# E's last rows from X directly, and two loads from ScalarE's queue

**Trace summary.** One profiled execution on the slowest core, in us unless ns is written; L12 is line 12 of the kernel. 1 busy time (PEld: TensorE's weight loads), 2 busy tenths in 40 slices (PEclk: granted clock), 3 DMA queues, 4 the chain that ended last, 5 costly groups with the idle time before them and its releaser, 6 DMA issues.

```text
span 732.9 us, 24968 instructions
## 1 busy us (share of the span) xinstructions
PE 711.2 (97%) x10580; PEld 672.2 (92%) x10580; DVE 503.5 (69%) x1188; ACT 426.9 (58%) x1085; POOL 385.0 (53%) x484
## 2 busy tenths in 40 slices
PE   9999999699899999999999999999999999999996
PEld 9999998244799999999999999999999999999995
DVE  3686642663477777777777777777777777777775
ACT  2336435600366666666666766666666666666663
POOL 1400092000176666666676766767666667667663
PEclk9999999899999999999999999999999999999998
DMA  9964535254301010101010110101010110100010
GB/s 365 393 221 157 158 130 174 88 201 171 116 17 46 24 46 16 47 16 48 22 46 23 39 46 24 46 17 46 17 53 16 46 40 22 46 2 32 2 38 23
DMA packets 44240, 56.40 MB, mean 77 GB/s; under 512 B 2913, under 2 KB 36449, under 8 KB 43105
## 3 DMA queue, kind: packets, MB, share of 16 engines
q1 hardware_dynamic: 43552, 53.75, 20.7%
q10 hardware_dynamic: 576, 1.06, 0.4%
HBM read 29.63 MB, written 25.17 MB: 75 GB/s over the span
## 4 chain that ended last, share of the span: by engine, by line
PE 91%; DVE 3%; ACT 2%; DMA 2%; issue 1%; POOL 0%; SPq 0%; DVEq 0%; POOLq 0%; ACTq 0%
PE bank L716 91%; ACT bank L428 2%; DMA x_rows<-X 2%; DVE h_hi L606 1%; DVE h_lo L633 1%; DVE p_state L606 1%; DMA E<-x_rows 0%; ACT outT L428 0%; POOL x_lo L392 0%; SPq L253 0%; SPq L244 0%; POOL X L385 0%; ACT cT L428 0%; POOL oh L389 0%; DVE E L583 0%
## 5 line engine op out<-in xcount | busy, mean ns | idle before, releaser
L716 PE MATMUL bank<-x_hi,W_hi 128*128 128x128 f16 x1536 | 219.9, 219 | 4.1 <-POOL x_lo L392 2.6
L716 PE MATMUL bank<-x_hi,W_lo 128*128 128x128 f16 x1536 | 219.9, 219 | 0.0
L716 PE MATMUL bank<-h_hi,W_hi 128*128 128x128 f16 x1340 | 186.5, 220 | 0.8
L716 PE MATMUL bank<-h_hi,W_lo 128*128 128x128 f16 x1340 | 186.4, 220 | 0.0
L716 PEld LDWEIGHTS bank<-x_hi,W_hi 128*128 128x128 f16 x1536 | 150.3, 98 | 5.5 <-POOL x_lo L392 3.0
L716 PEld LDWEIGHTS bank<-x_hi,W_lo 128*128 128x128 f16 x1536 | 150.5, 98 | 0.0
L716 PE MATMUL bank<-x_lo,W_hi 128*128 128x128 f16 x1536 | 148.7, 219 | 0.0
L428 ACT ACTIVATE bank<-bank,small,undo_sum 128x128 f32<-128x128 f32 x286 | 106.5, 430 | 69.6 <-PE bank L716 68.7
L716 PEld LDWEIGHTS bank<-h_hi,W_hi 128*128 128x128 f16 x1340 | 131.2, 98 | 3.4 <-DVE h_hi L606 3.4
L716 PE MATMUL bank<-h_lo,W_hi 128*128 128x128 f16 x1340 | 130.0, 219 | 3.5 <-DVE h_lo L633 3.5
L716 PEld LDWEIGHTS bank<-h_hi,W_lo 128*128 128x128 f16 x1340 | 131.6, 98 | 0.0
(11 more groups left out here) (95 smaller groups left out, 1292.8 us busy)
## 6 DMA issues: line engine op xcount, KB each, us to landing
l_rows<-mod SPq DMA_DIRECT2D x32, 256.0 KB, 2.0
L1T<-l_rows SPq DMA_DIRECT2D x64, 128.0 KB, 2.1
x_rows<-X SPq DMA_DIRECT2D x30, 256.0 KB, 3.0
E<-x_rows SPq DMA_DIRECT2D x30, 256.0 KB
out_x<-X SPq DMA_DIRECT2D x15, 512.0 KB, 2.6
X<-in_x SPq DMA_DIRECT2D x3, 2048.0 KB, 26.1
E<-in_w SPq DMA_DIRECT2D x1, 1792.0 KB, 17.4
E<-in_w SPq DMA_DIRECT2D x1, 1536.0 KB, 12.1
```

The source lines that it names most:

```text
L716: return nc.tensor.matmul(dst, lhsT, rhs, start=start, stop=True, skip_group_check=True)
```

**Timings so far.**

- time, median of 3 runs: 733.86 us (732.12 to 734.25)
- time of the profiled execution: 734.74 us
- its span: 732.9 us
- PE busy: 711.2 us (97%)
- VectorE (DVE) busy: 503.5 us (69%)
- ScalarE (ACT) busy: 426.9 us (58%)
- chain that ended last, by engine: PE 91%, DVE 3%, ACT 2%, DMA 2%

**Computes.**

```python
x = x + _L0_cond_ref(x, cond, Wx, Wh, b)    # tanh recurrence over the 64 steps
x = x + _L1_cond_ref(x, cond, weight)
x = x + _L2_cond_ref(x, cond, ...)          # GRU over the 64 steps
x = x + _L3_cond_ref(x, cond, ...)          # gated recurrence over the 64 steps

# _L1_cond_ref(Efou, y, weight), b = 128, img_size = 64, in_f = 256
w = scale * weight[:, :, :, 0] * y[:, None, :]
dnorm = jax.lax.rsqrt(jnp.sum(w * w, axis=2, keepdims=True) + 1e-08)
w = w * dnorm
E = Efou.reshape(b, in_f, img_size)         # the 64 x 256 block read anew as 256 x 64
x = jnp.einsum('boi,bil->bol', w, E)
return x.reshape(b, img_size, out_f)
```

**Modification.** Steps 62 and 63 (the last two of the last group of four) are no longer stored to `x1_rows` and loaded back. `rows_direct` copies them from X to E within SBUF: for each step four transfers, each from 64 partitions of X (512 bytes from each) to one partition of E (32 KB), with a wait for the step's `x1_ready` ahead of them, on SyncE's queue. The loads of steps 60 and 61, which wait for their stores, are issued by ScalarE after its last step of the first layer and ahead of the scaling of X. ScalarE waits for all of E's second half before it scales the last group of X. `E_SECOND` counts the new number of transfers.

```diff
--- before.py
+++ after.py
@@ -27,7 +27,7 @@
 SLOTS = 8
 MODS = 4
 W_HIGH_AT = 24
-E_SECOND = 32 * 7 + 16 * GROUP
+E_SECOND = 32 * 7 + 16 * 2 + 16 * 8
 B_BANKS = (6, 7, 2, 3, 4, 5, 0, 1)
 
 
@@ -127,7 +127,7 @@
         rnn_h = [sem(f"rnn_h{f}") for f in range(KC)]
         x1_ready = sem("x1_ready")
         x1_stored = [sem(f"x1_stored{i}") for i in range(4)]
-        last_stored = [sem(f"last_stored{i}") for i in range(GROUP)]
+        last_stored = [sem(f"last_stored{i}") for i in range(2)]
         e_first = sem("e_first")
         e_second = sem("e_second")
         xmax_ready = sem("xmax_ready")
@@ -225,6 +225,9 @@
         def flat(tile):
             return tile.rearrange("p c b -> p (c b)")
 
+        def e_step_at(j):
+            return 64 * (j // 2) + 32 + 16 * (j % 2) + 3
+
         block = ctx.enter_context(nc.Block())
 
         @block.sync
@@ -254,11 +257,14 @@
                                  ).then_inc(landed, 16)
 
             last = T // GROUP - 1
-            def load_e_step(j):
-                t = GROUP * last + j
-                at = 64 * (j // 2) + 32 + 16 * (j % 2) + 3
-                sp.wait_ge(last_stored[j], 32)
-                sp.dma_start(E[at:at + 13:4, 1, :], x1_rows[4 * t:4 * t + 4, :]).then_inc(e_second, 16)
+
+            def rows_direct(t):
+                sp.wait_ge(x1_ready, t + 1)
+                for c in range(KC):
+                    for h in range(2):
+                        at = e_step_at(t - GROUP * last) + 4 * (2 * c + h)
+                        sp.dma_start(E[at:at + 1, 1, :].rearrange("p (l b) -> p l b", b=B),
+                                     X[64 * h:64 * h + 64, t, c, :]).then_inc(e_second, 16)
 
             for g in range(last):
                 store_x1(GROUP * g, GROUP, x1_stored[g % 4])
@@ -271,12 +277,8 @@
             wait_stored(last - 1)
             load_e(last - 1, e_second)
             store_x1(GROUP * last + 1, 1, last_stored[1])
-            store_x1(GROUP * last + 2, 1, last_stored[2])
-            load_e_step(0)
-            load_e_step(1)
-            store_x1(GROUP * last + 3, 1, last_stored[3])
-            load_e_step(2)
-            load_e_step(3)
+            rows_direct(GROUP * last + 2)
+            rows_direct(GROUP * last + 3)
 
             def store_mod(n):
                 m, g = n // NG, n % NG
@@ -423,6 +425,11 @@
                 if W_HIGH_AT <= t < W_HIGH_AT + CHUNKS:
                     weight_high(t - W_HIGH_AT)
 
+            for j in range(2):
+                t, at = T - GROUP + j, e_step_at(j)
+                act.wait_ge(last_stored[j], 32)
+                act.dma_start(E[at:at + 13:4, 1, :], x1_rows[4 * t:4 * t + 4, :]).then_inc(e_second, 16)
+
             def gate(dst, bank, func, column, b, ready):
                 for f in range(KC):
                     last = nc.scalar.activation(dst[:, f * B:(f + 1) * B], bank[:, f * B:(f + 1) * B], func,
@@ -440,6 +447,7 @@
                 else:
                     for stored_step in last_stored:
                         act.wait_ge(stored_step, 32)
+                    act.wait_ge(e_second, E_SECOND)
                 x = X[:, GROUP * g:GROUP * (g + 1), :, :].rearrange("p t c b -> p (t c b)")
                 nc.scalar.activation(x, x, ACT.Copy, scale=scale[:, SA:SA + 1]).then_inc(x_scaled, 1)
             input_hi(0)
```

**After the run.** New time over old: 0.9952, so close to no change.

| kernel | median us | lowest to highest us | executions |
|---|---|---|---|
| before | 733.91 | 732.12 to 734.25 | 5 |
| changed | 729.77 | 729.56 to 731.12 | 5 |

The ratio is 0.9952, with a 95% interval of 0.9938 to 0.9967: 4.1 us less by the medians. All ratios here lie within 0.0002 of those of the means, so they need not repeat the medians; by the ratio it is 3.5 us less.

A forecast was written before the change was run, and what follows sets the result against it. TensorE was taken to wait for VectorE, and VectorE for E's last rows through SyncE's queue, a store and a load. Gains of 4.2 us (earlier start) and about 1.7 us (clock) sum to 5.9 us: 728.0 us, between 726.6 and 731.4.

The forecast's parts named there:

- both mechanisms: Before the GRU: VectorE gets E's last rows 4.2 us earlier, and TensorE's clock mostly stays up, about 1.7 us.
- the first of the two terms: At E's second half: VectorE starts 4.2 us earlier, out of a forecast gain of 5.9 us.
- VectorE starts near 131.1 us, 4.2 us earlier: At E's second half: VectorE's start, 135.31 us before, comes near 131.1 us, once step 61's load has landed.
- I expect them landed by about 129.5: Steps 62 and 63: eight direct transfers, issued at about 0.46 us each until 126.3 us, land by about 129.5.
- What then ends last is step 61: End of E's transfers: step 61's store lands near 127.5 us, its load from ScalarE's queue takes 3.56 us.
- The clock should mostly stay up: TensorE after its pause: a gap of some 2.3 us, not 6.5, mostly avoids half clock, saving about 1.7 us.
- What follows shifts as a whole: After the pause: work bound by TensorE shifts whole; ScalarE's scaling of X starts about 5 us later, unneeded before 160.
- The slower rival: Direct copies: all on one DMA engine, 512 packets take 28 us, kernel about 750 us; chance of slower 0.09.

**Why the prediction was right.**

The forecast was 728.0 us in a range of 726.6 to 731.4; the kernel took 729.77 us, 4.1 us less than before. The direction and both mechanisms were right, and the first of the two terms, the earlier start of VectorE, was too large.

The main cause: VectorE gets the last rows of E 3.1 us earlier (132.20 us, not 135.31), because the last two steps no longer queue for a store and then a load behind it, and TensorE's pause shrinks with that from 6.5 to 3.5 us, so that in the traced execution its granted clock stays at 1.00 where it had been 0.50 until 140 us. The second part is worth 2.0 us: the same work takes 49.98 us instead of 51.97. Together that is 5.1 us, the whole difference of the two traces. It was shown from both sides. With the transfers left as they were and TensorE kept busy on products of zeros through its pause, the old kernel became 2.7 us faster (ratio 0.9963, 0.9950 to 0.9976), and the 51.97 us became 49.98. With the pause filled in both kernels, the transfers alone still made 2.1 us, with some 1.4 us either way.

Point by point:

- "VectorE starts near 131.1 us, 4.2 us earlier": it started 3.1 us earlier. This is the term that was mis-sized, and the step of it that failed is "I expect them landed by about 129.5", said of the eight direct copies: they landed at 132.18. I priced their issue at the 0.46 us of a store, which puts the eighth at 125.8; they took 0.59 us in median, and the seventh 1.93 us, so that the eighth was issued only at 128.52. From there it took 3.66 us, about what I had allowed. The long issue goes with ScalarE issuing loads in the same microseconds: with those loads put back on SyncE's queue no copy's issue was longer than 0.75 us. How the two hold each other up, no run showed.
- "What then ends last is step 61", with 3.56 us for its load: the copies ended last, but only just. Step 61's store landed when I had said (its load was issued at 127.6 us), and the load's packets ended near 131.3 us, 0.2 us ahead of the copies'; a quarter of the last two copies' packets moved only when the load was through. So without the copies VectorE would have started only some tenths of a microsecond sooner, as an estimate, and not at 131.1 us: the load's 3.56 us were too few as well. In the four experiments the load that ended last took 3.83 to 4.88 us; with the pause filled in the changed kernel it was step 61's, at 132.51 us, after a store of 6.59 us where I had taken 5.35.
- "The clock should mostly stay up", about 1.7 us: right, 2.0 us measured in the traced execution. But it was said of a pause of 2.3 us, and the pause was 3.5; that the clock held through it is partly luck. With the direct copies alone TensorE ran dry at 129.55 us and its clock fell near 132.8 (an estimate from 1.00 in 130 to 132 us and 0.69 in 132 to 134 us), 3.2 us later.
- "What follows shifts as a whole": right; 545.6 us from the GRU's first product to the end in both traces. ScalarE's scaling of X began 5.2 us later and nobody waited for it.
- The slower rival, all copies on one engine and 750 us: it did not occur. One copy's packets took 1.7 us of engine time within half a microsecond, so several engines shared them.

Each half of the change gives a part. With ScalarE issuing the loads and no direct copies the kernel was 2.1 us faster than before (ratio 0.9972, 0.9960 to 0.9984), since the store of step 63 was no longer held back behind a waiting load (issued at 123.70, not 128.11 us). With the direct copies and all loads on SyncE it was 2.6 us faster (0.9965, 0.9953 to 0.9977). Both together are worth 3.5 us by the ratio of 0.9952; the intervals are too wide to say whether that is less than the sum. The traces, read up to the GRU, where the change stops acting, say more. VectorE started 1.8, 1.2 and 3.1 us earlier with the loads, the copies and both: the halves add up. The rest is the clock: the stretch from there to the GRU took 51.7, 52.3 and 49.98 us against 51.97. With one half TensorE's pause was 4.7 or 5.3 us and its clock fell, and only with both did it stay up.

That the medians differ by 4.1 us where the traces differ by 5.1 fits the executions that were traced: the old kernel's, 734.74 us, was longer than any of its five timed ones, and the new kernel's, 729.60 us, among its shortest. The new kernel's two longest executions had a lower granted clock over the whole (0.995 and 0.993, the traced one 0.998), so they may have gained less of the 2.0 us than the traced one; they were not traced.

**What to carry to other kernels.**

When a tuned kernel has a pause on TensorE, price it twice: by the time until the work can start, and by the clock that the work then runs at. Here the second was 2 of the 5 us between the traces, and products of zeros, added into a bank in the pause, got it back with no transfer moved. And before a round trip through memory is replaced, see whether its waits only stand in the wrong queue: a load that waits for its own store holds back every store behind it, and moving it to another engine's queue gave about half of the gain (2.1 of 3.5 us by the ratios).

**What the runs showed of the hardware.**

Issues from two queues are not free of each other: beside ScalarE's issues, one copy's issue on SyncE took 1.93 us (2.01 in the changed kernel with its pause filled), and without them at most 0.75.
The Trainium skill, "DMA: Bandwidth & Descriptors", section "Issuing engines are not separate DMA queues", states that transfers started by different engines run on the same engines, and that issuing from several saves only the sequencer's time. The trace of the changed kernel fits the first: packets of SyncE's copies stood still until packets on ScalarE's queue had ended, at 131.2 us. Issue time was not what the second queue saved here: moving the loads gave 2.1 us by taking a wait out of a queue.

The clock also falls in the kernel's last microseconds in some executions, and that is a source of their scatter. The last 72 products follow a pause of over 2 us for ScalarE and GpSimd; they took this long in the chains of the kernel before, of the changed one, and of the kernel with the loads alone moved:

```profile
722.38 5.83 PE bank L716 x72
```

```profile
717.24 5.83 PE bank L724 x72
```

```profile
720.21 4.21 PE bank L712 x72
```

1.6 us lie between the two lengths. In these microseconds the clock was granted at 0.50 in the kernel before, and at 1.00 in the one with the loads alone moved (724 to 726 and 722 to 724 us; columns as in the windows above):

```profile
724.00:726.00 2.00, 2.00 (x21) 2.00 (x20) 0.57 (x1) 0.00 (x0) 1.35 (x2) 0.50 0.00 0
```

```profile
722.00:724.00 2.00, 2.00 (x39) 2.00 (x37) 0.41 (x1) 0.81 (x2) 1.18 (x2) 1.00 0.00 0
```

The pause ahead of them was 2.33 us in both. Before and changed both have the long one, so the difference of those two traces is free of it; the traces of the experiments are not all alike in this (5.83 us in the changed kernel with its pause filled, 4.21 us in the three others). A comparison of single traces should be made up to the point where the change stops acting, and not by the spans.
